# Perceiver block on one core: the last three steps reordered around the two last tiles

**Profile.** One profiled execution on the slowest core, in us unless ns is written; L12 is line 12 of the kernel. 1 busy time (PEld: TensorE's weight loads), 2 busy tenths in 40 slices (PEclk: granted clock), 3 DMA queues, 4 the chain that ended last, 5 costly groups with the idle time before them and its releaser, 6 DMA issues.

```text
span 405.6 us, 10034 instructions
## 1 busy us (share of the span) xinstructions
PE 362.7 (89%) x4162; PEld 233.9 (58%) x4162; DVE 312.1 (77%) x592; ACT 253.8 (63%) x306; POOL 133.5 (33%) x148
## 2 busy tenths in 40 slices
PE   0438977999789999999999999999999999999996
PEld 0113943874444874578557855696559655974444
DVE  6888798999846788679876997589858975496353
ACT  3857985867787877783887388648865741334021
POOL 5320043426321226312541246124612371026041
PEclk9957999999999999999999999999999999999999
DMA  7999999399999499857867587748665000100002
GB/s 303 410 373 408 409 405 391 114 322 412 311 367 347 190 288 404 302 178 196 298 229 240 147 269 263 228 153 294 225 244 131 10 2 6 50 2 0 2 1 105
DMA packets 30243, 91.56 MB, mean 226 GB/s; under 512 B 8112, under 2 KB 8496, under 8 KB 30192
## 3 DMA queue, kind: packets, MB, share of 16 engines
q1 hardware_dynamic: 28320, 84.42, 58.5%
q10 hardware_dynamic: 1872, 6.40, 4.2%
HBM read 85.05 MB, written 4.19 MB: 220 GB/s over the span
## 4 chain that ended last, share of the span: by engine, by line
PE 60%; DVE 15%; DMA 9%; ACT 7%; SPq 4%; issue 3%; POOL 0%; DVEq 0%; ACTq 0%; POOLq 0%
DMA ring<-ctx 9%; PE R L1603 9%; PE T L1426 6%; PE R L1371 5%; PE R L1372 5%; PE R L1373 5%; PE C L1407 4%; ACT b L583 4%; PE R L1462 4%; PE R L1465 3%; PE R L1464 3%; PE T L1507 3%; SPq L371 2%; PE R L1491 2%; PE R L1378 1%
## 5 line engine op out<-in xcount | busy, mean ns | idle before, releaser
L583 ACT ACTIVATE b<-ring,quant,qpar 128x2048 uint8<-128x2048 f32 x61 | 126.4, 2093 | 14.3 <-DMA ring<-ctx 8.2
L1462 PE MATMUL R<-T_hi,Wqkv_hi 128*128 128x128 f16 x448 | 77.9, 220 | 0.0
L1465 PE MATMUL R<-T_hi,Wqkv_lo 128*128 128x128 f16 x448 | 77.7, 219 | 0.0
L1464 PE MATMUL R<-T_lo,Wqkv_hi 128*128 128x128 f16 x448 | 77.7, 219 | 0.0
L1407 PE MATMUL C<-b,aT 128*64 128x512 f16 x256 | 35.7, 411 | 12.9 <-ACT b L583 6.3
L485 POOL TENSOR_TENSOR Pr<-Pr,mx 128x512 f32<-128x512 f32 x32 | 35.4, 1118 | 30.5 <-DVE mx L1069 30.5
L334 POOL TENSOR_TENSOR Pr<-Pr,mx 128x512 f32<-128x512 f32 x20 | 20.7, 1044 | 74.7 <-DVE mx L1063 74.7
L1462 PEld LDWEIGHTS R<-T_hi,Wqkv_hi 128*128 128x128 f16 x448 | 43.9, 98 | 2.0
L1464 PEld LDWEIGHTS R<-T_lo,Wqkv_hi 128*128 128x128 f16 x448 | 43.9, 98 | 0.2
L1465 PEld LDWEIGHTS R<-T_hi,Wqkv_lo 128*128 128x128 f16 x448 | 43.8, 98 | 0.0
L1371 PE MATMUL R<-Wo,attT_hi 128*128 128x512 f16 x112 | 42.5, 379 | 0.6 <-DVE attT_lo L1081 0.5
(11 more groups left out here) (172 smaller groups left out, 845.4 us busy)
## 6 DMA issues: line engine op xcount, KB each, us to landing
ring<-ctx SPq DMA_DIRECT2D x64, 1024.0 KB, 7.7
ring<-L_attn_Wo SPq DMA_DIRECT2D x4, 1024.0 KB, 9.3
ring<-L_ffn_weight SPq DMA_DIRECT2D x4, 1024.0 KB, 5.2
Wo<-L_attn_Wqkv SPq DMA_DIRECT2D x7, 544.0 KB, 15.2
X<-x ACTq DMA_DIRECT2D x6, 512.0 KB, 4.6
out<-X ACTq DMA_DIRECT2D x6, 512.0 KB, 6.2
X<-x SPq DMA_DIRECT2D x2, 512.0 KB, 11.5
sgn<-L_attn_Wqkv SPq DMA_DIRECT2D x1, 544.0 KB, 18.0
```

Of the source, the lines that this page charges most:

```text
L583: e.activation(b8[:, c % BRING, :], ring[:, slot, :], ACT.Identity, scale=qR2, bias=qZ2).then_inc(s_rf[slot], 1)
L1462: e.matmul(dst, hi, rows[0], start=k == 0 and g == 0, stop=False, skip_group_check=True)
L1464: e.matmul(dst, hi, rows[1], start=False, stop=False, skip_group_check=True)
L1465: last = e.matmul(dst, lo, rows[0], start=False, stop=k == KT - 1, skip_group_check=True)
```

**Starting point.**

| | before |
|---|---|
| median of 3 runs | 407.84 us (407.27 to 409.49) |
| profiled execution | 407.38 us, its span 405.6 us |
| PE busy | 362.7 us (89% of the span) |
| DVE busy | 312.1 us (77%) |
| ACT busy | 253.8 us (63%) |
| POOL busy | 133.5 us (33%) |
| mean granted TensorE clock | 0.982 |
| chain that ended last | PE 60%, DVE 15%, DMA 9%, ACT 7% |

**Task.**

```python
x = x + quantised(layernorm(x)) @ quantised(ctx)           # per sequence, x: (16, 64, 1024)
qkv = layernorm(x) @ Wqkv                                 # 32 heads of 32, one k and one v for all
probs = softmax(q k^T * 32**-0.5 + alibi, causal)
x = x + (probs @ v) @ Wo
n = layernorm(x)
routing = softmax(n @ gate_w.T)                           # 8 experts
x = x + (n * (routing @ in_scale)) @ sign(weight).T * (routing @ out_scale) + bias
```

**Change tried.** The loop over whole steps now ends one step earlier, and `closing(Step(7), Step(8), Step(9))` replaces the last `opening`, the last `burst` and `tail` on all four engines. With m = 6 and t = 7, the order of work on TensorE from there on is: tile 5's FFN around tile 6's first attention half and tile 7's last context pieces; tile 7's k/v, queries and scores; tile 6's projection and tile 7's attention halves; tile 7's projection with tile 6's norm transposes, router and scales between its pieces; tile 6's FFN around tile 7's norm transposes and router; tile 7's FFN as before. In the list of before tile 6's projection stood ahead of tile 7's k/v, and tile 6's FFN around tile 7's attention. Of the `keep_clock` matmuls 2 and 3 stay of 15, 6, 2 and 3. GpSimd's root for the norm ahead of tile 7's attention (`inv_std(1, t)`) goes in front of one of tile 6's `normalize`. Tile 6's projection goes to `C`, its output scales and tile 7's second scores to `R[:, 2:4]`. In `project` only the calls with `ks[0] >= KT // 2` wait for the second half's remainder (`emptied(s, "O1")`), where any call that wasn't the first did so before, since a half is now cut into pieces.

```diff
@@ -97,11 +97,14 @@
     uses += of(0, "O0") + of(1, "Tk") + of(0, "PT10 PT11 O1")
     uses += of(1, "PT00 PT01 O0 PT10 PT11 O1")
     uses += of(0, "T20 T21 rl rT is0 is1")
-    for i in range(2, TILES + 1):
+    for i in range(2, TILES - 1):
         if i > 2:
             uses += of(i - 1, "PT00 PT01 O0 PT10 PT11 O1")
-        uses += of(i, "T10 T11 Tk") if i < TILES else []
-        uses += of(i - 1, "T20 T21 rl rT is0 is1")
+        uses += of(i, "T10 T11 Tk") + of(i - 1, "T20 T21 rl rT is0 is1")
+    m, t = TILES - 2, TILES - 1
+    uses += of(m, "PT00 PT01 O0") + of(t, "T10 T11") + of(m, "PT10 PT11") + of(t, "Tk") + of(m, "O1")
+    uses += of(t, "PT00 PT01 O0 PT10 PT11") + of(m, "T20 T21") + of(t, "O1")
+    uses += of(m, "rl rT is0 is1") + of(t, "T20 T21 rl rT is0 is1")
     return {use: n for n, use in enumerate(uses)}
 
 
@@ -119,16 +122,16 @@
         self.e.wait_ge(self.sem, self.n)
 
 
-def run_steps(entry, step_0, step_1, opening, burst, tail):
+def run_steps(entry, step_0, step_1, opening, burst, closing):
 
     entry()
     step_0(Step(0))
     step_1(Step(1), Step(2))
     burst(Step(2))
-    for i in range(3, TILES):
+    for i in range(3, TILES - 1):
         opening(Step(i))
         burst(Step(i))
-    tail(Step(TILES), Step(TILES + 1))
+    closing(Step(TILES - 1), Step(TILES), Step(TILES + 1))
 
 
 def at_least(e, sem, value):
@@ -326,7 +329,7 @@
 
         def scores_to(t, h):
 
-            return R[:, 2:4, :] if t < 2 and h == 1 else R[:, 0:2, :]
+            return R[:, 2:4, :] if t in (0, 1, TILES - 1) and h == 1 else R[:, 0:2, :]
 
         def subtract_max(e, t, h, b):
 
@@ -342,6 +345,8 @@
 
         def project_to(m, n):
 
+            if m == TILES - 2:
+                return C[:, n, :]
             return C[:, 1 - n, :] if m == 0 else R[:, n, :]
 
         def query_to(i, n):
@@ -351,6 +356,10 @@
         def ffn_to(t, n):
 
             return C[:, n, :] if t == TILES - 2 else R[:, 2 + n, :]
+
+        def outscale_to(t):
+
+            return R[:, 2:4, :] if t == TILES - 2 else R[:, 0:2, :]
 
         last_sums = (R[:, 2, :], C[:, 0, 0:HALF // 2], C[:, 1, 0:HALF // 2])
         last_cols = (slice(0, HALF), slice(HALF, 3 * HALF // 2), slice(3 * HALF // 2, H))
@@ -542,23 +551,34 @@
                 normalize(s.i, 0, 0)
                 normalize(s.i, 0, 1)
 
-            def tail(s, last):
-                t = TILES - 1
+            def closing(s, last, end):
+                m, t = s.i - 1, s.i
+                subtract_max(e, m, 1, 1)
+                normalize(m, 1, 0)
+                inv_std(1, t)
+                normalize(m, 1, 1)
+                with_bias(m - 1)
+                total(m - 1, 0)
+                total(m - 1, 1)
+                subtract_max(e, t, 0, 1)
+                normalize(t, 0, 0)
+                normalize(t, 0, 1)
                 subtract_max(e, t, 1, 1)
                 normalize(t, 1, 0)
                 normalize(t, 1, 1)
-                with_bias(t - 1)
-                total(t - 1, 0)
+                inv_std(2, m)
+                with_bias(m)
                 inv_std(2, t)
                 with_bias(t)
-                total(t - 1, 1)
+                total(m, 0)
+                total(m, 1)
                 x_t = X[t % XBUFS]
                 for n in range(2):
                     cols = last_cols[n]
                     e.wait_ge(s_fe, t * 2 + n + 1)
                     e.tensor_tensor(x_t[:, cols], x_t[:, cols], XL[:, cols], ALU.add).then_inc(s_y, 1)
 
-            run_steps(entry, step_0, step_1, opening, burst, tail)
+            run_steps(entry, step_0, step_1, opening, burst, closing)
 
 
         @block.scalar
@@ -610,7 +630,7 @@
                 e.wait_ge(s_T2, t * 2 + 2)
                 if t == TILES - 1:
                     e.wait_ge(s_y, t * 2)
-                e.activation(XL[:, :], R[:, 0:2, :].rearrange("p a n -> p (a n)"), ACT.Identity)\
+                e.activation(XL[:, :], outscale_to(t).rearrange("p a n -> p (a n)"), ACT.Identity)\
                     .then_inc(s_ose, 1)
 
             def store(s):
@@ -857,28 +877,54 @@
                 if s.next:
                     conv(s.i + 1, 6)
 
-            def tail(s, last):
-                t = TILES - 1
-                exp(t, 1, 0)
+            def closing(s, last, end):
+                m, t = s.i - 1, s.i
+                conv(t, 7)
+                exp(m, 1, 0)
                 pt_hi(s, 0, 0)
                 pt_hi(s, 0, 1)
-                exp(t, 1, 1)
+                exp(m, 1, 1)
+                o_hi(s, 0)
                 outscale_copy(s)
-                o_hi(s, 0)
+                t1_hi(s, 0)
+                t1_hi(s, 1)
                 pt_hi(s, 1, 0)
                 pt_hi(s, 1, 1)
+                k_copy(s)
+                v_copy(s)
+                k_hi(s)
                 o_hi(s, 1)
+                q_hi(s, 0)
+                store(s)
+                exp(t, 0, 0)
+                exp(t, 0, 1)
+                q_hi(s, 1)
+                exp(t, 1, 0)
+                pt_hi(last, 0, 0)
+                pt_hi(last, 0, 1)
+                exp(t, 1, 1)
+                o_hi(last, 0)
+                pt_hi(last, 1, 0)
...
                 for c, rows in enumerate(last_rows):
                     e.wait_ge(s_xs, t * 2 + c + 1)
                     hi_part(XS[0][:, rows, :], ln2T[:, rows, :], 1.0, s_xshi)
-                outscale_copy(last)
-
-            run_steps(entry, step_0, step_1, opening, burst, tail)
+                outscale_copy(end)
+
+            run_steps(entry, step_0, step_1, opening, burst, closing)
 
 
         @block.vector
@@ -1312,23 +1358,58 @@
                 row_sum(s.i, 0, 1)
                 softmax_in(s.i, 1)
 
-            def tail(s, last):
-                t = TILES - 1
-                row_sum(t, 1, 0)
+            def closing(s, last, end):
+                m, t = s.i - 1, s.i
+                row_sum(m, 1, 0)
                 pt_lo(s, 0, 0)
                 pt_lo(s, 0, 1)
-                row_sum(t, 1, 1)
+                x1(s)
                 o_lo(s, 0)
+                norm1(s)
+                row_sum(m, 1, 1)
                 result(s, 0)
+                t1_lo(s, 0)
+                t1_lo(s, 1)
                 pt_lo(s, 1, 0)
                 pt_lo(s, 1, 1)
+                result(s, 1)
+                v_lo(s)
+                k_lo(s)
                 o_lo(s, 1)
+                q_lo(s, 0)
+                scores_in(t, 0, 0)
+                scores_in(t, 0, 1)
+                row_max(t, 0, 0)
+                subtract_max(e, t, 0, 0)
+                row_max(t, 0, 1)
+                row_sum(t, 0, 0)
+                row_sum(t, 0, 1)
+                q_lo(s, 1)
+                softmax_in(t, 1)
+                row_sum(t, 1, 0)
+                pt_lo(last, 0, 0)
+                pt_lo(last, 0, 1)
+                row_sum(t, 1, 1)
                 x2(s, 0)
+                o_lo(last, 0)
                 x2(s, 1)
-                last_norm2(t)
+                pt_lo(last, 1, 0)
+                norm2(s)
+                pt_lo(last, 1, 1)
+                o_lo(last, 1)
                 router_max(s)
                 router_probs(s)
-                result(s, 1)
+                x2(last, 0)
+                xs(s, 0)
+                xs(s, 1)
+                xs_lo(s, 0)
+                xs_lo(s, 1)
+                x2(last, 1)
+                last_norm2(t)
+                result(last, 0)
+                router_max(last)
+                router_probs(last)
+                result(last, 1)
                 last_xs(0)
                 last_xs(1)
                 last_xs_lo(0)
@@ -1476,9 +1557,11 @@
                 e.wait_ge(s_qlo, s.i * 2 + h + 1)
                 if h == 0:
                     emptied(s, "Tk")
-                    if s.i > 1:
+                    if s.is_step(TILES - 1):
+                        e.wait_ge(s_ose, TILES - 2)
+                    elif s.i > 1:
                         e.wait_ge(s_x2, s.i * 2)
-                elif s.i > 1:
+                elif 1 < s.i < TILES - 1:
                     e.wait_ge(s_stt, piece(s.i, 0, 1) + 1)
                 for b in range(2):
                     for n in range(2):
@@ -1517,9 +1600,14 @@
                         e.wait_ge(s_qlo, 3 + n)
                     elif m == 1:
                         e.wait_ge(s_stt, piece(1, 0, 1) + 1)
+                    elif m == TILES - 2:
+                        e.wait_ge(s_k, TILES)
+                        e.wait_ge(s_v, TILES)
+                    elif m == TILES - 1:
+                        e.wait_ge(s_stt, piece(m, 0, 1) + 1)
                     else:
                         e.wait_ge(s_ose, m)
-                else:
+                elif ks[0] >= KT // 2:
                     emptied(s, "O1")
                 for k in ks:
                     if m == 0 and n == 0:
@@ -1577,7 +1665,7 @@
             def outscale(s, n):
 
 
-                if s.i <= TILES:
+                if s.i < TILES:
```

(103 more changed lines are left out.)

**Forecast.** The prediction took TensorE to bound the kernel where the change acts: 4.5 us of fillers plus 2.1 us idle, less 1.9 us of new waits, makes 4.7 us saved. It forecast 403.2 us, range 401.0 to 405.6 us.

**Outcome.** The kernel now needs 1.7% less time.

The kernel after takes 401.07 us (median of 4 runs, 400.98 to 401.11), against 407.98 us (407.27 to 409.49) for the one before in the same comparison: a ratio of 0.9829, 95% interval 0.981 to 0.9848, so 6.9 us less. The profiled span falls from 405.6 to 399.2 us, by 6.4 us. TensorE has 21 matmuls fewer and 4.9 us less of busy time (357.8 after 362.7 us), and its share of the span rises from 89% to 90%.

The account below looks back on a forecast made before the run.

Parts of the forecast that it names:

- TensorE bounds the new order: Where the change acts, TensorE was taken as the bound: busy for 41.93 of 42.00 us between 302 and 344 us.
- 6.6 us can go at most: Closing part of the kernel: fillers of 4.5 us plus idle time of 2.1 us were the most that could be saved.
- 21 x 0.216 = 4.5 us of fillers: TensorE's queue at the close: dropping 21 of the 26 filler matmuls, 0.216 us each, saves 4.5 us.
- 2.1 us of idle time: TensorE's idle time in four windows between 360 and 395 us, 2.1 us together, counted as time that can go.
- New waits of 1.9 us: New TensorE waits in the reordered closing part, estimated to take back 1.9 us of the 6.6 us.
- 0.2 us at tile 7's first scores: Only a quarter of the second query half covers the ScalarE and VectorE split before the scores; some 0.2 us show.
- 0.5 us behind tile 7's transposes: The key/value product stands close behind its transposes, with ScalarE and VectorE steps between: a wait of 0.5 us.
- 0.3 us each at the second scores and the norm's transposes: Estimated new waits of 0.3 us at tile 7's second scores and 0.3 us at the norm's transposes.
- 0.6 us for other places: New waits anywhere else in the new order, estimated at 0.6 us in all.
- The steps from the last router's transpose on keep their length: End of the kernel: from the last router's transpose on, the order is unchanged and takes as long as before.
- The way to the other side, VectorE falling behind its new list: VectorE's late splits and sums in its new in-order list hold TensorE up for over 7 us: about 408.5 us.

**Why the prediction was right, and which of its terms was mis-sized.**

**The main cause.** The last stages were bound by the latency of the last tile's own chain (softmax, projection, norm, router), with TensorE kept busy by 21 filler matmuls whose results nobody reads and idle for 2.1 us more. The change puts the other tile's real work there: tile 7's queries precede tile 6's projection, so that tile 7's first score sums start 11 us earlier (344.54 against 355.80 us on VectorE) and its softmax runs under that projection, and tile 6's FFN runs under tile 7's norm and router. The 21 matmuls can then go. With the new order and the 21 fillers kept the kernel took 405.81 us against 407.86 us before, so the order gives 2.05 us, with the small edits to GpSimd's root, VectorE's row sum and the projection's wait that go with it; taking the fillers out gives the other 4.7 us, down to 401.07 us. Those 4.7 us came with the new order alone: with the fillers taken out of the old order the kernel took 411.48 us, and with tile 6's FFN put in their place but tile 6's projection left ahead of tile 7's queries 410.91 us.

**TensorE bounds the new order, and 6.6 us can go at most: right on the first, too tight on the second.** The prediction took 21 x 0.216 = 4.5 us of fillers and 2.1 us of idle time off TensorE's queue. Putting the fillers back into the new order costs 4.7 us of time and 4.4 us of span, so they do cost their full length there. In the old order they cost nothing: without them the last router's transpose started 0.2 us earlier. The span fell by 6.4 us with 0.8 us of idle time left, and the median by 6.9 us, so 6.6 us was not a bound.

**New waits of 1.9 us: the term that was mis-sized.** The prediction had 1.9 us of new waits take back a part of the 6.6 us, which left 4.7 us. The windows of TensorE show 0.8 us of idle time from 330 us on. The prediction had 0.2 us at tile 7's first scores, where its window holds 0.07 us in ten; 0.5 us behind tile 7's transposes, where 0.2 us showed; 0.3 us each at the second scores and the norm's transposes, where nothing showed at the scores and less than 0.1 us at the transposes of the last tile; and 0.6 us for other places, where 0.4 us showed. It laid a gap on every short hand-over, while the order has other products standing between nearly every split and its use. The gain of 6.9 us is 2.2 us more than the 4.7 us forecast, and the waits are 1.1 us of that. A further 0.6 us is in the span (6.6 - 0.8 = 5.8, measured 6.4): between tile 7's context pieces and the last router's transpose TensorE's busy time fell from 71.96 to 67.00 us, 0.4 us more than the fillers, and the cause of that is open. The last 0.5 us is the difference between the fall of the medians, 6.9 us, and that of the two profiled spans, 6.4 us: the profiled execution of the kernel before took 407.38 us, 0.6 us less than its median, and that of the kernel after 400.98 us, 0.1 us less. That the time still came inside the range is in part luck: it was 0.07 us over the low end.

**The steps from the last router's transpose on keep their length: right**, 12.83 us before and 12.84 us after. But this was taken for granted. In these runs it held only where the clock did, and the prediction never asked what the fillers did besides filling. With them taken out of the old order, TensorE waited 3.1 us for the last norm and 1.1 us for the last router, the granted clock went from 1.00 to 0.50 (2.4 to 1.2 GHz), and the same steps took 16.4 us. With 30 of the 32 matmuls of tile 6's FFN left out of the new order, it waited 2.7 and 1.6 us and they took 15.8 us, so that the kernel with 6.5 us less work was 2.2 us slower (403.25 us); with 18 fillers in those gaps they took 12.8 us again and the kernel 400.57 us. The Trainium skill, page "TensorE: Matmul & The Clock Gate", section "What's actually happening", states that a gate sets TensorE's clock by how busy it has been of late; the windows of these runs agree, with 0.50 behind the bare waits and 1.00 where they were filled.

**The way to the other side, VectorE falling behind its new list, with about 408.5 us: it did not come true.** From 318 us on, TensorE's longest wait for VectorE in the kernel after is 0.2 us. But a late VectorE is close by, and by another road than the full list that the prediction had in mind. With GpSimd's root for tile 7's norm put back behind both normalisings, VectorE's row sum with it, and the projection's wait put back at every piece, the kernel took 409.03 us, no better than before (408.18 us in the same comparison). Of the 7.8 us of span that this costs, 2.1 us are the later root, 1.9 us a norm that takes 2.75 in place of 0.81 us beside an addition on GpSimd, 2.1 us the clock at half rate that follows the wait of 4.4 us for that norm, and 1.6 us the wait at the projection. The two parts were undone together, and these shares are read from where the chain slips; no run undoes one of them alone. The prediction gave no value to either part. So the gain hangs on these small edits as much as on the large ones.

**Left open.** No run moves tile 6's projection alone and leaves its FFN in place, so that the share of each in the 2.05 us is not measured.

**What to carry to other kernels.**

Before you take out filler matmuls, ask what stands in their place. Here they cost their full length once TensorE was the bound, and less than nothing while they stood in a wait: two bare waits, of 3.1 and 1.1 us or of 2.7 and 1.6 us, made the steps behind them 3.6 and 2.9 us longer. To cover the chain of the last tile, start that chain earlier by moving the other tile's longest independent product behind its queries, and keep what the last tile doesn't wait for (here the other tile's FFN) for the end. When a list of one engine is reordered, look at what another engine runs beside each long instruction, and at every wait that was written for uncut pieces.

**What the runs showed of the hardware.**

- The granted clock fell after short bare stretches. With 30 matmuls of the FFN left out, TensorE waited 0.5 us, ran a single matmul, and waited 2.7 us, up to 381.38 us. In windows of one microsecond the clock was 1.00 up to 382 us, 0.67 in the next, and 0.50 from 383 to 392 us, although TensorE was fully busy from 388 us on. A single wait of 1.5 us, with full work on both sides, left it at 1.00 (the kernel with the small parts undone, 375 to 380 us), and so did waits of 0.5 us at most in the kernel before, between 360 and 380 us.
- Short waits in close order lowered it too: with the FFN moved last in the old order, none of TensorE's waits was longer than 1.5 us, but it was busy for only 2.41 us between 360 and 365 us, and the clock was 0.50 in the five behind.
- VectorE's norm of 128x1024 f32 in SBUF took 0.80 to 0.82 us in all fifteen places of the kernel before and of the kernel after, and 2.75 us once, with GpSimd's root put back: GpSimd's addition of 128x1024 f32, also in SBUF, had started 0.14 us ahead of it. It ended at 335.82 us, 0.55 us behind the end of the addition at 335.27 us. The Trainium skill, page "SBUF — State Buffer", section "Who interferes with whom", states that a `tensor_scalar` on VectorE, where it runs in a mode that uses two ports, and GpSimd take one pair of ports by an exclusive lock, and that the later one blocks until the first is done. The trace does not name the mode; it agrees on the order and roughly on the size: blocked for all of the addition the norm would have ended at 335.27 + 0.81 = 336.08 us, 0.26 us later than it did.
